# A two-layer mixture kernel on one core: the middle of the kernel in eight groups of two tiles instead of four of four

## The chip, the cores and the metric

The kernel runs as one program on one core of one Trainium2 chip. The metric is the device time of one execution in microseconds, as the median over runs. In profile rows PE is TensorE's matmul stream, PEld its weight loads (they overlap PE), DVE is VectorE, ACT is ScalarE, POOL is GpSimd and SP is SyncE, which here only issues DMAs.

## What is computed

One sequence of 2048 tokens with 128 features goes through four blocks, with a layer norm before each and each result normalised (its mean taken out by centring the weights) and added to x:

```python
# 1. higher-order linear attention, 16 heads of 64
G   = G + k_t (k_t . C_QV);  S_K = S_K + k_t k_t^T;  C_QV = C_QV + q_t v_t^T
o_t = q_t . (S_K @ C_QV - G)
# 2. experts: 2 shared + 8 routed (top 2 by softmax), hidden 256
y = sum_e combine[t, e] * (silu(x @ w1[e].T) * (x @ w3[e].T)) @ w2[e].T
# 3. selective scan, 16 states for each of the 128 features
delta = softplus(x @ W_delta);  decay = exp(delta[:, :, None] * A)
h = h * decay + (delta * x)[:, :, None] * B[:, None, :]
y = sum_n h[:, :, n] * C[:, n]          # then layer norm and @ W_ctx
# 4. feed-forward with 2 of 8 experts chosen for the whole sequence, gelu
```

All of it is float32 in and out. Products that need the precision are done as three fp32r products of upper and lower parts.

## The kernel before

The 2048 tokens are 16 tiles of 128 tokens (`NT`). The order of the work on every engine is written out by hand; semaphores join the engines, and each engine works strictly in its own order.

**Slots.** `attention_slot(s)` for s = 0 to 16 is a software pipeline over the tiles: slot s projects tile s and finishes the attention of tile s-1, and the row statistics of tile s-2 are done on DVE. Products go through a ring of five PSUM banks; a sixth bank (`MISC`) serves the other blocks, and two (`DECAY`) hold the scan's decays.

**Groups.** Four tiles (`GT = 4`, `G = 512` tokens) form a group, `NG = 4`. When a group's rows are there, `expert_group(g)` runs between two slots (after slots 5, 9, 13 and at the end; `EXPERTS_AFTER`): for each of 10 experts PE does two halves of six products of 128 x 512 (L986 to L988) into banks 0 to 3, ACT takes Silu of one result (L1283), DVE multiplies by the other (L1610), and PE does the second layer of the expert before (L967). DVE adds the result, weighted by the router's choice (L1599; the router is `route_choice` and `route_weights`, short DVE steps in the first three experts). A half of expert i+1 waits for the same half of expert i to have been multiplied on DVE. ACT loads the Silu table ahead of a group and the exponential table behind it (L1277, L1284).

**Prepared slots.** In the slot after an expert group (6, 10, 14; `PREPARE_IN`) the group's result is normalised and added to x on DVE (`group_start`, `group_sum`, `group_end`), normalised again on ACT (L1180), transposed on PE (L722), and gives B, C (`bc_product`, L1004) and delta (`z_product`, L1008; three ACT operations; `delta_sum`). The B and C rows go to HBM (`save_bc`) and come back spread over all partitions (`spread`).

**Scan steps.** Step j handles one of 16 states for one group: 64 steps in all. ACT computes the decay (L1158), POOL the drive delta * x * B (L610), DVE the scan along the tokens (L1494), POOL the product with C (L626) and its addition into y (L633), ACT saves the last column as the state (L1166). Four steps run in each of the slots 7 to 15, two in slot 16 and two just behind it (`STEPS`), 40 in all (`EARLY`). The other 24, eight of group 2 and sixteen of group 3, come after the last expert group; there DVE computes the drive as well (L1481), a ring of four buffers is used, and for group 3 PE sums the products in PSUM (L1026).

**Tail.** Norms, the product with W_ctx and the chosen feed-forward, in groups of 512 columns; it starts when y of the last group is copied (L1322).

## Time and profile before

| what | us |
|---|---|
| median of 3 runs (754.5 to 758.11) | 756.09 |
| the profiled execution | 758.03 |
| its span, from first to last instruction | 756.3 |
| TensorE busy | 633.6 |
| VectorE busy | 469.8 |
| ScalarE busy | 315.8 |
| GpSimd busy | 306.3 |

The mean granted TensorE clock is 0.927 of full speed. How to read rows: in a table by stretch the columns are the stretch (us from the span's start), its length, the busy time of PE, PEld, DVE, ACT and POOL with the number of instructions, the granted clock (1.00 is full speed), the share of time in which the DMA engines were busy, and GB/s. In a group of instructions they are line, engine, operation, output and inputs with their shapes, count, then total busy us and mean ns of one, then idle us ahead of them with what ended it. In a timeline they are start and duration in us, engine, line, operation and count, with the idle time ahead in brackets and what ended it. The stages follow one another on PE: slot 0 to 24.93, slots 1 to 5 to 131.36, experts of group 0 to 179.00, slots 6 to 9 to 268.95, experts of group 1 to 316.35, slots 10 to 13 to 410.71, experts of group 2 to 458.06, slots 14 to 16 and the start of the last group to 532.54, experts of group 3 to 580.99, scans to 644.5, tail to 756.3.

### The profile page before, as it was taken

What the parts mean: (1) busy time and instruction counts of PE and PEld (TensorE: products, weight loads), DVE (VectorE), ACT (ScalarE), POOL (GpSimd) and SP (SyncE); (2) the same over time, 40 slices, a digit from 0 to 9 for tenths busy, and PEclk for the clock granted to TensorE, in tenths of its full rate; (3) what the DMA queues carried; (4) which work ended last, traced back from release to release, by engine and by line L of the source; (5) the groups of instructions that cost most, each with busy time, mean ns of one, the idle gap of its engine ahead of it and who ended that gap; (6) DMA issues with size and microseconds to landing.
All of it is one profiled execution on the core that took longest, in us unless ns stands there. A gap on an engine that the chain in (4) does not pass through costs nothing. (4 is left out here: it accounts for less than half of the span.)

```text
span 756.3 us, 16269 instructions
## 1 busy us (share of the span) xinstructions
PE 633.6 (84%) x6464; PEld 533.4 (71%) x6464; DVE 469.8 (62%) x1107; ACT 315.8 (42%) x622; POOL 306.3 (40%) x285
## 2 busy tenths in 40 slices
PE   5999998999999999989999998993897226544994
PEld 4898996888798888958987887883786011333773
DVE  6447434556366665566666658475456888466886
ACT  2543344223555632364556224653322533453451
POOL 3021222001168730075777004677000899231773
PEclk9999999999999999989999999998799559755998
DMA  9300000000334410022544000445300265001000
GB/s 320 112 16 16 13 6 16 1 1 15 89 100 112 115 56 1 1 55 94 119 118 116 13 1 18 108 106 140 137 1 1 44 228 176 1 0 56 1 29 29
DMA packets 34927, 48.77 MB, mean 64 GB/s; under 512 B 3746, under 2 KB 16420, under 8 KB 34468
## 3 DMA queue, kind: packets, MB, share of 16 engines
q1 hardware_dynamic: 34852, 47.73, 22.1%
q8 instruction: 52, 0.85, 0.5%
q14 instruction: 23, 0.19, 0.1%
HBM read 42.21 MB, written 1.31 MB: 58 GB/s over the span
## 5 line engine op out<-in xcount | busy, mean ns | idle before, releaser
L1212 ACT ACTIVATE arena<-bank 128x512 f32<-128x512 f32 x222 | 123.9, 594 | 106.4 <-PE bank L776 48.6
L1283 ACT ACTIVATE arena<-bank 128x512 f32<-128x512 f32 x80 | 47.6, 597 | 126.9 <-PE bank L988 126.1
L1610 DVE TENSOR_TENSOR arena<-bank,arena 128x512 f32<-128x512 f32 x80 | 55.1, 691 | 70.9 <-ACT arena L1283 70.9
L1630 DVE TENSOR_TENSOR arena<-bank,mask 128x512 f32<-128x512 f32 x128 | 79.4, 682 | 19.5 <-PE bank L833 12.7
L585 POOL TENSOR_TENSOR r_rstd<-r_var,neg_half 128x4 f32<-128x4 f32 x12 | 12.8, 1069 | 171.2 <-DVE r_var L1438 170.8
L967 PEld LDWEIGHTS bank<-w2T,arena 128*128 128x128 f32 x640 | 76.9, 191 | 2.8
L967 PE MATMUL bank<-w2T,arena 128*128 128x128 f32 x640 | 77.2, 275 | 0.0
L986 PE MATMUL bank<-arena_r,weights_r 128*128 128x512 f32 x160 | 67.5, 422 | 8.7 <-POOL weights_r L596 3.8
L1640 DVE TENSOR_TENSOR arena<-bank,arena 128x512 f32<-128x512 f32 x28 | 19.4, 692 | 84.5 <-PE bank L790 84.4
L1158 ACT ACTIVATE bank<-delta,negA 128x512 f32<-128x512 f32 x64 | 43.9, 689 | 52.8 <-DVE weights L1494 30.7
L626 POOL TENSOR_TENSOR hc<-hs,bc_ring 128x512 f32<-128x512 f32 x37 | 47.3, 1277 | 41.6 <-DVE hs L1494 41.6
L987 PE MATMUL bank<-arena_r,weights_r 128*128 128x512 f32 x160 | 63.8, 398 | 0.0
L988 PE MATMUL bank<-arena_r,weights_r 128*128 128x512 f32 x160 | 63.7, 398 | 0.0
L1494 DVE TENSOR_TENSOR_SCAN hs<-bank,state,drive 128x512 f32<-128x512 f32 x40 | 50.3, 1276 | 4.6 <-POOL drive L610 4.2
L610 POOL TENSOR_TENSOR drive<-dx,bc_ring 128x512 f32<-128x512 f32 x40 | 51.3, 1283 | 1.5 <-DMA bc_ring<-bc_rows 1.0
L633 POOL TENSOR_TENSOR xT<-xT,hc 128x512 f32<-128x512 f32 x37 | 47.8, 1291 | 0.3
L1599 DVE SCALAR_TENSOR_TENSOR arena<-bank,combine,arena 128x128 f32<-128x128 f32 x128 | 36.0, 345 | 15.7 <-PE bank L967 15.7
L711 POOL TENSOR_TENSOR weights_r<-arena,weights_r 128x512 fp32r<-128x512 f32 x24 | 32.8, 1375 | 22.0 <-DVE weights_r L1848 22.0
L986 PEld LDWEIGHTS bank<-arena_r,weights_r 128*128 128x128 f32 x160 | 31.1, 194 | 14.9 <-issue 5.5
L1026 PE MATMUL bank<-weights,ident 128*128 128x512 f32 x32 | 18.9, 692 | 25.3 <-POOL weights L626 25.1
L626 POOL TENSOR_TENSOR weights<-weights,arena 128x512 f32<-128x512 f32 x24 | 37.4, 1582 | 1.1
L1378 ACT ACTIVATE arena<-bank,b1s 128x512 f32<-128x512 f32 x32 | 22.0, 689 | 34.1 <-PE bank L1122 34.1
(202 smaller groups left out, 1363.4 us busy)
## 6 DMA issues: line engine op xcount, KB each, us to landing
bc_ring<-bc_rows SPq DMA_DIRECT2D x40, 512.0 KB, 4.9
arena<-bc_rows SPq DMA_DIRECT2D x24, 512.0 KB, 6.8
arena<-arena SPq DMA_DIRECT2D x32, 128.0 KB, 4.9
x<-x_dram SPq DMA_DIRECT2D x4, 256.0 KB, 7.5
weights<-w1T_dram SPq DMA_DIRECT2D x1, 1024.0 KB, 5.9
weights<-w3T_dram SPq DMA_DIRECT2D x1, 1024.0 KB, 8.2
w2T<-w2T_dram SPq DMA_DIRECT2D x1, 1024.0 KB, 10.3
arena<-W_dram SPq DMA_DIRECT2D x4, 256.0 KB, 2.8
```

Of the source, the lines that this page charges most:

```text
L610: pool.tensor_tensor(drive_of(j), dx_of(g), bc_of(j)[:, 0], ALU.mult).then_inc(drive_pool, 1)
L626: pool.tensor_tensor(dst, hs_of(j), bc_of(j)[:, 1], ALU.mult).then_inc(hc_done, 1)
L633: pool.tensor_tensor(group_T(g), group_T(g), hc_of(j), ALU.add).then_inc(y_added, 1)
L967: ins = pe.matmul(b[:, k * P:(k + 1) * P], hid[:, i % 2, m, k * P:(k + 1) * P], w2T[:, e, m, :], start=(k == 0 and m == 0 and i != 1), sto ...
L986: pe.matmul(bank[b][:], w_hi[:, e, part_m], xg_hi, start=True, stop=False)
L987: pe.matmul(bank[b][:], w_hi[:, e, part_m], xg_lo, start=False, stop=False)
L988: ins = pe.matmul(bank[b][:], w_lo[:, e, part_m], xg_hi, start=False, stop=True)
L1212: act.activation(dst, bank[bank_of(job)][:], ACT.Copy).then_inc(drained[bank_of(job)], 1)
L1283: act.activation(sil[:, m, :], bank[2 * m][:], ACT.Silu).then_inc(sil_ready, 1)
L1494: dve.tensor_tensor_scan(hs_of(j), bank[DECAY[j % 2]][:], drive_of(j), state[:, n:n + 1], ALU.mult, ALU.add).then_inc(scan_done, 1)
L1610: dve.tensor_tensor(hid[:, i % 2, m, :], bank[2 * m + 1][:], sil[:, m, :], ALU.mult)\
L1630: dve.tensor_tensor(dst, bank[bank_of(job)][:], mask[:], ALU.mult)\
```

## The change

- `GT` becomes 2, `G` 256 and `NG` 8; a new width `W = 512` (`IT = 4` tiles, `NI = 4`) keeps the attention banks, the input norms and the whole tail as they were.
- The expert groups run after slots 3, 5, 7, 9, 11, 13, 15 and at the end, with 256 columns a product. The prepared slots are 4, 6, 8, 10, 12, 14 and 16; in slot 16 the group's transposes and products stand behind `y`. The splits of the expert weights are done in slots 1 to 3 (`SPLIT_IN`) instead of 1 to 5.
- A scan step now takes two states side by side for 256 tokens, 64 steps of 512 columns as before: one drive and one product with C for both, two scans and two decays of 256 columns. Steps start in slot 5, so 48 (`EARLY`) run beside attention and 16 are left behind the last expert group.
- The y sums of the first six groups go into `y_sum` on POOL and are folded into y once a group (`y_fold`); those of the last sixteen steps are summed on PE, two products of 256 columns a step, where before PE did so for the last sixteen and POOL for the eight ahead of them. They are copied by ACT in `y_out`.
- `moe_out` and `x_scan` get buffers of their own.

```diff
+W = 512
+IT = W // P
+NI = NT // IT
+
+GT = 2
 G = GT * P
 NG = NT // GT
...
+NH = NS // 2
...
-STEPS = {s: list(range(PER_SLOT * (s - 7), PER_SLOT * (s - 6))) for s in range(7, NT + 1)}
+STEPS = {s: list(range(PER_SLOT * (s - 5), PER_SLOT * (s - 4))) for s in range(5, NT + 1)}
...
-NSTEP = NG * NS
+NSTEP = NG * NH
+
+LATE = EARLY // NH
...
+SPLIT_IN = {1: range(0, 4), 2: range(4, 7), 3: range(7, NE)}
...
-                pool.tensor_tensor(drive_of(j), dx_of(g), bc_of(j)[:, 0], ALU.mult).then_inc(drive_pool, 1)
+                pool.tensor_tensor(pair(drive_of(j)), dx_twice(g), pair(bc_of(j)[:, 0]), ALU.mult)\
+                    .then_inc(drive_pool, 1)
...
-                pool.tensor_tensor(group_T(g), group_T(g), hc_of(j), ALU.add).then_inc(y_added, 1)
+                pool.tensor_tensor(y_sum[:], y_sum[:], hc_of(j), ALU.add).then_inc(y_added, 1)
+
+            def y_fold(g):
+
+                pool.wait_ge(y_added, NH * g + NH - 1)
+                pool.tensor_tensor(group_T(g), y_sum[:, 0:G], y_sum[:, G:2 * G], ALU.add).then_inc(y_added, 1)
...
-            for j in range(EARLY, (NG - 1) * NS):
-                scan_step(j)
-            for j in range((NG - 1) * NS, NSTEP):
+            for j in range(EARLY, NSTEP):
                 weighted(j)
...
+                if last:
+                    scan_transposes(prepared)
+                    bc_product(prepared)
+                    z_product(prepared)
...
-                            pe.matmul(bank[b][:], w_hi[:, e, part_m], xg_hi, start=True, stop=False)
-                            pe.matmul(bank[b][:], w_hi[:, e, part_m], xg_lo, start=False, stop=False)
-                            ins = pe.matmul(bank[b][:], w_lo[:, e, part_m], xg_hi, start=False, stop=True)
+                            ab = bank[b][:, 0:G]
+                            pe.matmul(ab, w_hi[:, e, part_m], xg_hi, start=True, stop=False)
+                            pe.matmul(ab, w_hi[:, e, part_m], xg_lo, start=False, stop=False)
+                            ins = pe.matmul(ab, w_lo[:, e, part_m], xg_hi, start=False, stop=True)
...
-            for n in range(NS):
-                pe.wait_ge(hc_done, (NG - 1) * NS + n + 1)
-                pe.matmul(bank[0][:], ident[:], hc_of((NG - 1) * NS + n), start=(n == 0), stop=(n == NS - 1),
-                          skip_group_check=True).then_inc(yacc_done, 1)
+            for j in range(EARLY, NSTEP):
+                g, n = j // NH, j % NH
+                pe.wait_ge(hc_done, j + 1)
+                for u in range(2):
+                    ins = pe.matmul(bank[NG - 1 - g][:, 0:G], ident[:], pair(hc_of(j))[:, u],
+                                    start=(n == 0 and u == 0), stop=(n == NH - 1 and u == 1), skip_group_check=True)
+                ins.then_inc(yacc_done, 1)
...
-                act.activation(bank[DECAY[j % 2]][:], delta_of(g), ACT.Exp, scale=negA[:, n:n + 1]).then_inc(decay_ready, 1)
+                for u in range(2):
+                    ins = act.activation(bank[DECAY[j % 2]][:, u * G:(u + 1) * G], delta_of(g), ACT.Exp,
+                                         scale=negA[:, 2 * n + u:2 * n + u + 1])
+                ins.then_inc(decay_ready, 1)
...
+                if last:
+                    behind(0)
+                    copy("o0", o_T[:, 0:W])
+                    copy("o1", o_T[:, W:2 * W])
+                    group_normed(prepared)
+                    y_copy()
+                    scan_input(prepared)
+                    bc_copy(prepared)
+                    behind(1)
+                    row_normed(s - 2)
+                    softplus_terms(prepared)
+                    return
...
-                dve.tensor_tensor_scan(hs_of(j), bank[DECAY[j % 2]][:], drive_of(j),
-                                       state[:, n:n + 1], ALU.mult, ALU.add).then_inc(scan_done, 1)
+                for u in range(2):
+                    dve.tensor_tensor_scan(pair(hs_of(j))[:, u], bank[DECAY[j % 2]][:, u * G:(u + 1) * G],
+                                           pair(drive_of(j))[:, u], state[:, 2 * n + u:2 * n + u + 1],
+                                           ALU.mult, ALU.add).then_inc(scan_done, 1)
...
             row_start(NT - 1)
+            delta_sum(NG - 2)
             scan_step(STEPS[NT + 1][0])
             row_sum(NT - 1)
             scan_step(STEPS[NT + 1][1])
```

## Rows read from the trace of the kernel before

**Rows 1.** Busy time by stretch, all engines.

```profile
64.03:131.36 67.33, 63.11 (x953) 56.44 (x953) 35.86 (x76) 28.32 (x55) 15.97 (x25) 1.00 0.06 14
131.36:179.00 47.64, 47.64 (x289) 42.36 (x289) 25.65 (x68) 13.45 (x22) 1.01 (x1) 0.97 0.00 1
179.00:204.99 25.99, 23.65 (x326) 19.30 (x325) 13.35 (x47) 12.59 (x25) 3.63 (x5) 1.00 0.28 69
204.99:225.72 20.73, 20.73 (x317) 18.64 (x317) 12.19 (x23) 12.04 (x25) 14.03 (x13) 1.00 0.34 99
246.77:268.95 22.18, 21.46 (x321) 19.09 (x321) 14.08 (x24) 12.84 (x28) 16.44 (x15) 1.00 0.41 115
316.35:345.74 29.39, 26.29 (x325) 20.61 (x324) 19.01 (x49) 14.20 (x30) 14.79 (x14) 0.88 0.24 66
410.71:458.06 47.35, 46.49 (x288) 41.41 (x289) 26.59 (x69) 15.22 (x24) 3.55 (x3) 1.00 0.04 12
506.97:532.54 25.57, 11.25 (x182) 9.70 (x181) 14.66 (x26) 9.36 (x21) 18.21 (x18) 0.82 0.54 162
580.99:605.20 24.21, 5.12 (x9) 1.40 (x8) 21.31 (x44) 9.54 (x23) 17.32 (x12) 0.58 0.18 37
605.20:644.50 39.30, 18.91 (x32) 5.60 (x32) 32.31 (x33) 13.71 (x33) 36.77 (x23) 0.78 0.57 193
```

**Rows 2.** Groups of instructions by line and shape.

```profile
L1610 DVE TENSOR_TENSOR arena<-bank,arena 128x512 f32<-128x512 f32 x80 | 55.1, 691 | 70.9 <-ACT arena L1283 70.9
...
L596 POOL TENSOR_TENSOR weights_r<-weights,weights_r 128x256 fp32r<-128x256 f32 x20 | 14.2, 740 | 38.1 <-DVE weights_r L1521 38.1
...
L1264 ACT ACTIVATE y_sb<-bank 128x128 f32<-128x128 f32 x16 | 4.4, 276 | 54.6 <-PE bank L932 54.6
...
L1569 DVE TENSOR_TENSOR hit<-logit,top 128x32 f32<-128x32 f32 x8 | 1.5, 192 | 0.3
```

**Rows 3.** Timeline, first expert group: logits, second layer, two expert starts.

```profile
135.31 1.09 PEld L947 LDWEIGHTS bank<-routerT,xT 128*128 128x128 f32 x8
...
143.69 1.95 PE L967 MATMUL bank<-w2T,arena 128*128 128x128 f32 x16
...
145.39 0.48 PE L986 MATMUL bank<-arena_r,weights_r 128*128 128x512 f32 x1
...
149.91 0.48 PE L986 MATMUL bank<-arena_r,weights_r 128*128 128x512 f32 x1
```

**Rows 4.** Timeline, start of the second expert group.

```profile
270.94 1.28 ACT L1277 ACT_TABLE_LOAD   x1
...
272.24 1.08 ACT L1283 ACTIVATE arena<-bank 128x512 f32<-128x512 f32 x2
...
273.61 0.53 PE L986 MATMUL bank<-arena_r,weights_r 128*128 128x512 f32 x1 [0.88 <-DVE arena L1610]
```

**Rows 5.** Timeline, TensorE in slot 10.

```profile
327.40 0.50 PE L808 MATMUL bank<-Wk_hi,xt_hi 128*128 128x512 f32 x1 [2.07 <-DVE arena L1630]
...
330.59 1.12 PE L722 MATMUL bank<-ident,arena 128*128 128x128 f32 x4 [1.04 <-ACT arena L1180]
```

**Rows 6.** Busy time in slot 10 after these waits.

```profile
331.00:335.70 4.70, 4.70 (x12) 2.34 (x10) 2.73 (x3) 2.99 (x7) 4.18 (x4) 0.50 0.42 95
```

**Rows 7.** Timeline, transposes ahead of the last expert group.

```profile
529.45 1.11 PE L722 MATMUL bank<-ident,xn 128*128 128x128 f32 x4 [8.62 <-ACT xn L1174]
```

**Rows 8.** Timeline, VectorE in the scans after the last expert group.

```profile
608.98 1.66 DVE L1481 TENSOR_TENSOR weights<-dx,arena 128x512 f32<-128x512 f32 x1 [1.41 <-DMA arena<-bc_rows]
...
619.00 1.28 DVE L1494 TENSOR_TENSOR_SCAN weights<-bank,state,weights 128x512 f32<-128x512 f32 x1 [1.25 <-POOL weights L626]
...
625.33 1.27 DVE L1494 TENSOR_TENSOR_SCAN weights<-bank,state,weights 128x512 f32<-128x512 f32 x1
...
627.11 1.27 DVE L1494 TENSOR_TENSOR_SCAN weights<-bank,state,weights 128x512 f32<-128x512 f32 x1
...
637.77 2.45 DVE L1494 TENSOR_TENSOR_SCAN weights<-bank,state,weights 128x512 f32<-128x512 f32 x2
```

More of the change, by code:

```diff
@@ L571, in _ @@
             pool.wait_ge(const_set, 3)
-            for g in range(1, NG):
+            for g in range(1, NI):
                 input_rstd(g)
@@ L1288, in _ @@
             attention_slot(0)
-            for g in range(1, NG):
+            for g in range(1, NI):
                 input_copy(g)
@@ L1687, in attention_slot @@
                     centre(W_ctx[:].unsqueeze(1), 1)
-                if prepared is not None:
+                if prepared is not None and not last:
                     delta_sum(prepared)
```

491 lines of the change are left out of this document (250 added, 241 removed).

## The prediction

> **What bounds the kernel now.** I first cut the span into its stages (busy time by stretch) and asked in each who is never idle. In the expert stretches TensorE (PE) is: 47.64 us busy of 47.64 for the first group, 46.49 of 47.35 for the third [rows 1]. In a plain attention slot with scan steps PE is busy 20.73 of 20.73 us, while VectorE (DVE) has 12.19, ScalarE (ACT) 12.04 and GpSimd (POOL) 14.03 [rows 1]: the forty scan steps that run beside attention cost almost nothing. The slot after an expert group ("prepared slot": its result goes into x and to the scan's inputs) is different: 25.99 and 29.39 us, PE busy 23.65 in the first [rows 1]. After the last expert group nothing covers the scans any more: 24.21 + 39.30 = 63.51 us, in which DVE is busy 53.63 and POOL 54.09 [rows 1], both at a step's pitch. So the change trades this uncovered stretch, bound by DVE and POOL, against stretches bound by PE. The order of reading is: stage table, then the timeline of one expert period, of one expert start, of one prepared slot, and of the last scans.
>
> **Part 1, the uncovered scans: -24.5 us.** Before, 24 steps are left (8 of group 2, 16 of group 3); after, 16, since 48 of 64 fit beside attention (slots 5 to 17). In the steady part a step takes 627.11 - 625.33 = 1.78 us of DVE (drive, then scan) [rows 8]. Two full scans back to back take 2.45 us, so one is worth 1.19 and the next pays a start-up; nothing shows a scan of half width. If it scales with its columns, two halves cost 1.19; if it keeps the start-up that a DVE operation shows (192 ns at 32 columns, 691 at 512 [rows 2]: 1.04 ns a column, 158 ns fixed, about half of it hidden in a queue), 1.27. I take 1.27, so 1.86 us a step. First stretch before: 24.21 = 8 x 1.78 + 10.0, of which DVE is idle 2.9 and 7.1 is four-tile work (last addition, statistics, sums, delta). After: 8 x 1.86 = 14.9, half of 7.1, and 1 us idle: 19.5. Second stretch before: 39.30 = 16 x 1.78 + 10.8; after, 8 x 1.86 = 14.9 and of the 10.8 there go the two waits of 1.41 (transfer) and 1.25 (POOL) [rows 8], about 1.8 in which POOL runs behind (it loses the eight additions into y, which go to PE), and 1.7 by half widths: 4.6 stays, 19.5 in all. Sum 39.0 against 63.5. Bounds: if only the eight steps go and all else stays, 63.5 - 14.2 + 1.3 = 50.6; if the start is covered better, 36. POOL's 54.09 us were 24 products and 8 additions, some 1.6 us each; 16 products make 26 us in 39, under DVE's pitch. ACT now issues two exponentials a step, each half of a 512-column operation of some 0.6 us (two in 1.08 [rows 4]) with its own fixed part; with the state's copy that is about 1.1 us, under 1.86. PE's two short sums per step replace a long one and hide as before.
>
> The Trainium skill ("VectorE: DVE Perf Modes", section "The TRN2 errata — SBUF-src ops pay a fixed extra latency per instruction") says that operations which read SBUF pay a fixed cost per instruction and advises tiles of 512 elements or more; this change halves many tiles to 256. The rows on DVE agree with a fixed part (158 ns), and by that advice everything that is halved should be split as little as possible; it is what the next part adds up.
>
> **Part 2, the expert groups: +26 us.** Four groups become eight with the same number of columns in all, so the ideal is half of 47.4, 23.7 each. What is added per group:
> (a) Start-up of narrow products. A steady expert takes 149.91 - 145.39 = 4.52 us, 1.70 of it the second layer (16 records from 143.69 to 145.39), so 2.82 the twelve products of 512 columns, 228 ns each and 0.09 at the turn [rows 3]. Of 256 columns none is shown: 213 ns at 2.4 GHz would be streaming and 15 the rest, so 107 + 15 = 122 ns if the weight load hides. Upper bounds: eight loads with only 8 moving columns come in 1.09 us, 128 ns a piece after the first [rows 3], and a load's own record is some 190 ns, which would bind if loads did not overlap. I take 122 to 128: an expert costs 0.85 + 1.48 + 0.09 = 2.42 us instead of 2.26, so +1.6 per group (below, were a narrow product exactly half of 228, it is 0).
> (b) The start. In the second group PE begins at 268.95; ACT must finish its exponential, load the Silu table (270.94), and only at 272.24 makes the first Silu, so PE waits 0.88 us until 273.61 although it had 2.73 us of products and 1.05 of logits to do meanwhile [rows 3, 4]. At half width PE has only 1.9 us of cover while the chain shrinks just by the narrower Silu and product (ACT: 276 ns at 128 columns, some 597 at 512, so about 380; DVE 424 [rows 2, 4]) and grows by ACT's second exponential: the next product starts 4.5 us after the group's start instead of 4.66. The wait is 2.5 us. Half of 0.88 was in the 23.7, so +2.0.
> (c) The router's 19 small steps on DVE (192 ns each, barely narrower [rows 2]) now stand between products that PE wants every 1.2 us instead of 2.3. Following the queue, two products come late by 0.1 to 0.3 us: +0.5. The end of the last expert waits 0.3 for its own Silu, where before it was covered: half of that is counted in (b), so 23.7 + 1.6 + 2.0 + 0.5 is 27.8, and following one group through its queues gives 27.2; I take 27.4 for six groups. The first and the last start after a long wait with the table loaded, 25.9 and 26.7. Together 217 (27.1 on average) against 47.64 + 47.40 + 47.35 + 48.45 = 191 (the boundaries in [rows 1]): +26. Bound below: 23.7 each, -1; above: with some 190 ns a product, 62 more.
>
> The Trainium skill ("TensorE: Matmul & The Clock Gate", section "LDWEIGHTS (loading the stationary operand)") gives a weight load as its columns divided by 1.2, in ns: 107 for 128 columns. The second layer's records of 106 ns agree with loads hiding behind 107 ns of streaming; by that rule (a) is at its favourable end, and without it the figures above stand as they are.
>
> **Part 3, the slots 3 to 15: -1 us.** Six prepared slots instead of three, six plain slots that lead into experts instead of three. A prepared slot needs 23.65 - 20.73 = 2.9 us more of PE for four tiles, so 1.45 for two: 22.2. Its stalls of 2.07 (masked b scores late on DVE) and 1.04 (normalised x late on ACT) [rows 5] come from the group's row work on DVE: 19.01 us busy against 14.08 in a slot without it [rows 1], 4.9 us, half of which goes; that is more than 2.07, but m_bias still waits behind a POOL drive. I leave 1.2 us: 23.4 each. Plain slots before experts: 22.18 now with four transposes, 22.0 after. Slot 3 takes over slot 5's ending: weight splits crowd into three slots, the last slot splits three experts on POOL instead of two (2 x 740 ns each [rows 2]), so the first experts wait some 1.5 us longer. 27.4 + 6 x 23.4 + 6 x 22.0 = 299.8, against 67.3 (64.03 to 131.36) + 90.0 (179.00 to 268.95) + 94.4 (316.35 to 410.71) + 48.9 (458.06 to 506.97) = 300.6 [rows 1]. Bounds: 12 better or worse, 1 us a slot.
>
> **Part 4, slot 16: +4.3 us.** This slot has little PE work and a chain: 25.57 us, PE busy 11.25 [rows 1], ending in an 8.62 us wait for the last normalised row [rows 7]. Group 6's preparation is put into it. On DVE's queue delta_sum(6) stands ahead of scan, row_sum(15), scan and row_end(15), which the last experts wait for; it waits in turn for transposes, two products and five ACT operations behind y: 5 x 0.38 + 1.45 + an exponential pair and a row (1.3) = 4.7, less 0.6 of row_start: +4.1. The group's sums ahead of the b scores add 0.7, the narrower start of the experts gives back 0.5. Bounds 0 (if hidden in the row chain) and 7. The queues passed: SP saves group 6's rows and then issues eight spreads, all under the last experts; POOL's y_fold (about 0.74, by its 256-wide row [rows 2]) comes once in eight steps and replaces most of an addition; it has no waiter before the tail.
>
> **Part 5, TensorE's clock: +4 us.** In slot 10, after the two stalls, the granted clock is 0.50 for 331.00 to 335.70 [rows 6], half of 2.4 GHz, and costs about 2.4 us; after the 0.88 us wait it stayed full. Six starts with 2.5 us idle lie between; I take two or three more such episodes of 1.5 to 2 us. Bounds 0 and 20. Norms and the last FFN stay at 512 columns: 0.
>
> **Sum** against the profiled execution's 758.0 us (span 756.3): 758.0 - 24.5 + 26 - 1 + 4.3 + 4 = 766.8. The median of the runs shown, 756.1, is 1.9 lower, so I forecast 765.
>
> **Rivals.** (1) Faster: the group boundary is cheap. Place: the start of each expert group. If DVE and ACT reach the first Silu as early as PE needs it (the scan ahead of it on DVE could drain early, since slots are lighter on DVE after halving), (b) and (c) fall away and a group costs 24.6 on average instead of 27.1: -20, and no clock episodes, -4: 766.8 - 24 - 1.9 = 741. It decides from 27.1 - 8.8/8 = 26.0 us a group, below which the change gains. For it: in the first group, without a scan ahead, PE never waits. Against: with scans ahead it waits in both traced groups though cover is twice as long. Chance 0.28, at 741 to 752. (2) The clock stays low after most starts: some 3 us lost at each of seven groups instead of 4 in all, 765 + 17 = 782; for it 0.50 in rows 6, against it that shorter waits left it full: 0.12. (3) Weight loads bind at 256 columns (190 ns): 765 + 62 = 827; against it the 106 ns records: 0.06. (4) The forecast, 753 to 777: 0.54.
>
> **Chances.** Half a per cent of 756.1 (752.3 to 759.9) is about what a measurement can tell from no change. Below: 0.25 from rival 1. Within: 0.03 of rival 1 and 0.17 of the forecast's lower end, 0.20. Above: 0.55. The range 744 to 788 leaves out a tenth on each side.
>
> **What would show it.** After the last expert group about 39 us until y is copied, DVE's pitch 1.86; if it is 50, part 1 is wrong. Expert stretches near 27 us with a wait of 2 to 3 us before their second expert, products every 0.12 us; 24.6 is rival 1, 0.19 rival 3. Prepared slots near 23.4 with stalls under 1.5. Slot 16 near 30 with DVE idle ahead of delta_sum. Clock 0.5 in short pieces behind group starts. The forecast falls mainly if ACT's chain at the group's start is shorter than I made it.

## The result, and the profile after

| | before | after |
|---|---|---|
| median of 4 runs each, side by side | 755.3 us | 775.97 us (772.48 to 777.36) |
| ratio | | 1.0258, 95% interval 1.0229 to 1.0286 |
| profiled execution | 758.03 us (span 756.3) | 775.08 us (span 773.3) |

The kernel became slower by 2.6%. The forecast was 765 us, slower by 9; the direction was right, the size under half of the measured 20.7 us. The stages, each from its first TensorE (PE) instruction to that of the next stage, in the two profiled executions:

| stage | before | after | forecast | measured |
|---|---|---|---|---|
| slots 0 to 2 | 64.03 | 61.68 | 0 | -2.35 |
| slots 3 to 15 | 300.55 | 307.5 | -1 | +6.9 |
| slot 16 | 25.57 | 28.41 | +4.3 | +2.8 |
| expert groups, with the clock | 190.84 | 223.0 | +30 | +32 |
| uncovered scans | 63.5 | 40.7 | -24.5 | -22.8 |
| tail | 111.8 | 112.0 | 0 | +0.2 |

Two of these differences belong to the execution and not to the change. Slot 0 ended between 22.5 and 25.4 us in all the executions looked at, whichever kernel it was, so -2.35 is no gain. And before's slot 10 had in its profiled execution a piece at half clock [rows 6] that a4, b1 and b3 don't have there (below): 29.39 against 27.2 us. Without the two, slots 3 to 15 cost +9.1 and the whole +21.6, close to the 20.7 of the medians.

Busy time by stretch of the kernel after: slot 3, slot 4, a middle expert group, slot 14 (prepared), slot 15 (plain), the next group, slot 16, and the two halves of the uncovered scans. It answers to [rows 1]; the columns are the same.

```profile
61.68:89.63 27.95, 21.44 (x319) 18.95 (x319) 19.91 (x36) 10.77 (x21) 10.17 (x15) 0.96 0.05 11
115.88:138.77 22.89, 22.32 (x323) 19.18 (x323) 11.27 (x35) 10.83 (x23) 2.99 (x5) 1.00 0.29 69
160.50:188.87 28.37, 25.86 (x207) 25.46 (x206) 17.14 (x56) 11.40 (x26) 3.20 (x3) 0.94 0.10 20
490.15:514.55 24.40, 22.86 (x323) 19.11 (x322) 16.86 (x40) 12.50 (x30) 14.17 (x14) 1.00 0.28 79
514.55:537.19 22.64, 21.67 (x320) 18.80 (x319) 15.07 (x29) 13.54 (x32) 17.47 (x16) 1.00 0.39 103
537.19:565.39 28.20, 25.70 (x205) 25.30 (x205) 17.13 (x56) 11.40 (x26) 3.20 (x3) 0.94 0.09 22
565.39:593.80 28.41, 12.36 (x185) 9.88 (x185) 17.78 (x45) 10.96 (x29) 19.08 (x19) 0.86 0.36 105
620.59:639.81 19.22, 8.77 (x28) 6.30 (x28) 18.97 (x39) 8.63 (x26) 11.81 (x9) 0.64 0.21 41
639.81:661.33 21.52, 13.30 (x45) 8.27 (x44) 17.32 (x27) 8.95 (x27) 14.07 (x10) 0.92 0.45 162
```

Before, PE was busy all of the first group and all but 0.9 us of the third; now 2.5 us of each middle group are idle, and the mean granted clock in it is 0.94. The place is the start. Timeline of all engines at the start of the seventh group (it answers to [rows 4]):

```profile
537.19 0.36 PE L1024 MATMUL bank<-arena_r,weights_r 128*128 128x256 f32 x1
...
538.46 0.87 ACT L1198 ACTIVATE bank<-delta,negA 128x256 f32<-128x256 f32 x2 [0.96 <-DVE hs L1553]
...
539.48 1.28 ACT L1327 ACT_TABLE_LOAD   x1
...
540.77 0.66 ACT L1333 ACTIVATE arena<-bank 128x256 f32<-128x256 f32 x2
...
541.67 0.58 PE L1024 MATMUL bank<-arena_r,weights_r 128*128 128x256 f32 x1 [2.46 <-DVE arena L1670]
```

ScalarE (ACT) waits for the slot's last scan, makes two exponentials for it, copies a state, loads the Silu table and only then makes the first Silu. PE runs out of work at 539.2 and goes on 4.48 us after the group's start. After the wait it comes back at half clock; busy time by stretch up to the wait's end, then 3.8 us, then the rest of the group:

```profile
537.19:541.60 4.41, 2.02 (x16) 1.92 (x16) 1.56 (x4) 3.22 (x7) 2.49 (x2) 0.98 0.15 48
541.60:545.40 3.80, 3.73 (x20) 3.74 (x21) 2.24 (x12) 0.77 (x2) 0.00 (x0) 0.58 0.46 102
545.40:565.39 19.99, 19.95 (x172) 19.64 (x170) 13.33 (x44) 7.41 (x17) 0.71 (x1) 1.00 0.01 2
```

Products follow each other by 0.21 us in the second stretch and by 0.12 in the third. Groups of instructions by line and shape, whole span, for the halved operations; L1670 answers to L1610 in [rows 2]:

```profile
L1670 DVE TENSOR_TENSOR arena<-bank,arena 128x256 f32<-128x256 f32 x160 | 67.3, 424 | 77.9 <-ACT arena L1333 77.5
...
L1553 DVE TENSOR_TENSOR_SCAN hs<-bank,state,drive 128x256 f32<-128x256 f32 x96 | 65.5, 734 | 13.0 <-POOL drive L635 12.3 <-issue 0.4
...
L1333 ACT ACTIVATE arena<-bank 128x256 f32<-128x256 f32 x160 | 60.7, 383 | 130.3 <-PE bank L1026 130.2
L1198 ACT ACTIVATE bank<-delta,negA 128x256 f32<-128x256 f32 x128 | 55.2, 467 | 47.1 <-DVE hs L1553 31.5 <-DVE weights L1553 14.8
```

Timeline of VectorE (DVE) in the steady part of the uncovered scans, as in [rows 8]: drive, two half scans, drive.

```profile
649.42 0.67 DVE L1539 TENSOR_TENSOR weights<-dx,arena 128x512 f32<-128x512 f32 x1
650.00 1.39 DVE L1553 TENSOR_TENSOR_SCAN weights<-bank,state,weights 128x256 f32<-128x256 f32 x2
651.30 0.67 DVE L1539 TENSOR_TENSOR weights<-dx,arena 128x512 f32<-128x512 f32 x1
```

A step takes 651.30 - 649.42 = 1.88 us (forecast 1.86) and covers two states of 256 positions; before, one state of 512 positions took 1.78.

### The profile page after: what moved, and what is told of

Read it like the earlier page. It is cut to its first block and busy times, and to the rows that moved or that the text cites. A ratio compares the mean times of both kernels' runs of the same rounds, so it can differ in the third digit from the quotient of the medians.

```text
span 773.3 us, 18010 instructions
## 1 busy us (share of the span) xinstructions
PE 653.0 (84%) x6992; PEld 577.0 (75%) x6992; DVE 507.6 (66%) x1343; ACT 352.9 (46%) x803; POOL 317.0 (41%) x312
## 3 DMA queue, kind: packets, MB, share of 16 engines
q1 hardware_dynamic: 35044, 47.71, 22.2%
## 5 line engine op out<-in xcount | busy, mean ns | idle before, releaser
L1254 ACT ACTIVATE arena<-bank 128x512 f32<-128x512 f32 x222 | 123.9, 592 | 85.6 <-PE bank L806 39.2
L1333 ACT ACTIVATE arena<-bank 128x256 f32<-128x256 f32 x160 | 60.7, 383 | 130.3 <-PE bank L1026 130.2
L1024 PE MATMUL bank<-arena_r,weights_r 128*128 128x256 f32 x320 | 101.6, 318 | 20.7 <-DVE arena L1670 14.8
L1670 DVE TENSOR_TENSOR arena<-bank,arena 128x256 f32<-128x256 f32 x160 | 67.3, 424 | 77.9 <-ACT arena L1333 77.5
L1026 PE MATMUL bank<-arena_r,weights_r 128*128 128x256 f32 x320 | 94.8, 296 | 0.0
L1025 PE MATMUL bank<-arena_r,weights_r 128*128 128x256 f32 x320 | 94.7, 296 | 0.0
L609 POOL TENSOR_TENSOR r_rstd<-r_var,neg_half 128x2 f32<-128x2 f32 (+1 forms) x16 | 14.4, 898 | 177.0 <-DVE r_var L1496 176.6
L1024 PEld LDWEIGHTS bank<-arena_r,weights_r 128*128 128x128 f32 x320 | 65.5, 205 | 22.3 <-DVE arena L1670 15.4
L1198 ACT ACTIVATE bank<-delta,negA 128x256 f32<-128x256 f32 x128 | 55.2, 467 | 47.1 <-DVE hs L1553 31.5
L1553 DVE TENSOR_TENSOR_SCAN hs<-bank,state,drive 128x256 f32<-128x256 f32 x96 | 65.5, 734 | 13.0 <-POOL drive L635 12.3
L1700 DVE TENSOR_TENSOR arena<-bank,arena 128x512 f32<-128x512 f32 x28 | 19.4, 692 | 70.9 <-PE bank L820 70.9
L1025 PEld LDWEIGHTS bank<-arena_r,weights_r 128*128 128x128 f32 x320 | 65.5, 205 | 0.0
L1026 PEld LDWEIGHTS bank<-arena_r,weights_r 128*128 128x128 f32 x320 | 65.4, 204 | 0.0
L659 POOL TENSOR_TENSOR y_sum<-y_sum,hc 128x512 f32<-128x512 f32 x42 | 53.3, 1270 | 0.9
```

The costliest lines, as they stand in the source:

```text
L1024: pe.matmul(ab, w_hi[:, e, part_m], xg_hi, start=True, stop=False)
L1025: pe.matmul(ab, w_hi[:, e, part_m], xg_lo, start=False, stop=False)
L1026: ins = pe.matmul(ab, w_lo[:, e, part_m], xg_hi, start=False, stop=True)
L1198: ins = act.activation(bank[DECAY[j % 2]][:, u * G:(u + 1) * G], delta_of(g), ACT.Exp, scale=negA[:, 2 * n + u:2 * n + u + 1])
L1254: act.activation(dst, bank[bank_of(job)][:], ACT.Copy).then_inc(drained[bank_of(job)], 1)
L1333: act.activation(sil[:, m, :], bank[2 * m][:, 0:G], ACT.Silu).then_inc(sil_ready, 1)
```

## The experiments

"Group" is an expert group; "prepared" and "plain" slots are as in the prediction. Each ratio is to the kernel before, run on the same chip.

### What the expert groups' extra time is

**a1: the fourth scan step ahead of the slot's last rows.** VectorE and ScalarE; the same edit is b3's, in the kernel before.

```diff
                 if t >= 0:
                     row_end(t)
+                if s in EXPERTS_AFTER:
+                    scans(3)
...
-                scans(3)
+                if s not in EXPERTS_AFTER:
+                    scans(3)
...
                     expert_input(EXPERTS_AFTER[s])
+                    behind(3)
                 if not first:
                     y_copy()
-                behind(3)
+                if s not in EXPERTS_AFTER:
+                    behind(3)
```

> The kernel after with one edit: in the six slots that lead into experts, the slot's fourth scan step (its two exponentials on ScalarE, its two scans on VectorE) is issued ahead of the slot's last rows instead of behind them, so that at the start of the experts ScalarE goes at once to the copies of the expert input, the table load and the Silu. Theory L (the starts of the expert groups are late because ScalarE is behind, and TensorE idles there and comes back at half clock): the first product that waits for the input halves comes about 2 us earlier in each of the six starts, the granted clock there rises, and the time falls by 12 to 20 us, to about 756 to 764. Rival N (the groups are dear because a product of 256 columns costs more than half of one of 512, and the start is set by VectorE and the gathers): no change within 2 us. Rival B (the earlier step only pushes back rows that TensorE waits for in the slot): the slots before experts grow by 1 to 2 us each, and the time rises by up to 8 us.

Measured: 756.37 us, ratio 1.0012 (0.9988 to 1.0035). One reordering gives back 19.6 us, all that the change cost. The six middle groups take 24.9 us on average instead of 28.3, and the slots ahead of them are no longer (slot 3, which the edit doesn't touch, took 29.5 us in a1, a2 and c1 and 27.95 in the kernel after and b2). Timeline of the same start as above, in a1:

```profile
521.50 0.36 PE L1024 MATMUL bank<-arena_r,weights_r 128*128 128x256 f32 x1
...
521.85 1.28 ACT L1329 ACT_TABLE_LOAD   x1
...
523.14 0.66 ACT L1335 ACTIVATE arena<-bank 128x256 f32<-128x256 f32 x2
...
524.04 0.39 PE L1024 MATMUL bank<-arena_r,weights_r 128*128 128x256 f32 x1 [0.52 <-DVE arena L1672]
```

The table load starts 0.35 us after the group instead of 2.3, PE waits 0.52 us instead of 2.46, and products go on at 0.12 us: after this short wait the granted clock is 1.00. Theory L holds: the order of ScalarE's queue at the start sets the wait. Rivals N and B fall.

**a2 and a3: no table loads in the experts**, in the kernel after and in the kernel before. The Silu of the experts is left out; a Copy stands in its place.

```diff
-                act.preload_act_table(ACT.Silu)
...
-                        act.activation(sil[:, m, :], bank[2 * m][:, 0:G], ACT.Silu).then_inc(sil_ready, 1)
-                act.preload_act_table_set("natural_log_exp_and_others")
+                        act.activation(sil[:, m, :], bank[2 * m][:, 0:G], ACT.Copy).then_inc(sil_ready, 1)
```

> The kernel after without the two table switches of each expert group: the Silu is replaced by a Copy, so the Silu of the experts is left out. Theory L: the load of the Silu table lies on the path to the first product on the hidden values in each of eight groups; without it the start wait falls by about 1.3 us and the half clock behind it mostly goes, in all 1.5 to 3 us per group, 10 to 20 us: about 756 to 766. Rival N (the start is set by VectorE's part of the input or by the products): under 3 us.

> The kernel before without the two table switches of each expert group: the Silu is replaced by a Copy, so the Silu of the experts is left out. Four groups instead of eight, so by theory L half of what the same edit gives the kernel after: 4 to 8 us, and the gap between the two kernels narrows from 20 us by 6 to 12 us. Rival N: both fall by the same, under 3 us, and the gap stays at 20 us.

Measured: a2 765.36 us, a3 753.45 us, against 775.97 and 755.7 without the edit: 10.6 and 2.2 us, so the gap narrows by 8. The middle groups fall to 25.4 us in a2 (from 28.3) and the third group to 46.3 in a3 (from 47.4). a2's groups gave 18 us; part came back, as prepared slots took 25.3 to 25.7 us instead of 24.4 and slot 16 30.9 instead of 28.4. The loads are not gone but moved: the traces show 18 of them in a2 and in the kernel after, 10 in a3 and before. The line taken out behind a group loaded one set for exponential and logarithm; now ScalarE loads a table ahead of the logarithm in each prepared slot and another ahead of the next exponential. Timeline of a2, ScalarE and PE, at the end of slot 14 and the start of slot 15:

```profile
500.90 1.28 ACT L1244 ACT_TABLE_LOAD   x1
...
503.69 1.16 PE L848 MATMUL bank<-arena 64*128 64x128 f32 x16 [0.65 <-ACT arena L1254]
...
507.69 1.28 ACT L1198 ACT_TABLE_LOAD   x1
```

ScalarE's last copies of the slot stand behind the first load, and PE waits 0.65 to 1.0 us for one of them in each such slot from 6 on; in slot 16 its wait for the last normalised row is 11.95 us instead of 9.51. So a2 shows what the load costs at a group's start (3 us with the clock), not what a kernel without the loads would gain.

**b2: sixteen idle products while PE waits**, in the six middle groups of the kernel after.

```diff
                         logits(g)
+                        if 0 < g < NG - 1:
+                            pe.wait_ge(drained[4], USES[GT * (g + 1) + 1, 4])
+                            for _ in range(16):
+                                pe.matmul(bank[4][:, 0:G], w1_hi[:, ORDER[0], 0:P], xg_hi, start=True, stop=True,
+                                          skip_group_check=True)
```

> The kernel after with 16 products of 256 columns, that no one reads, put on TensorE ahead of its wait for the expert input in the six middle groups (into a bank that is free there). Theory C (the half clock behind the start comes from TensorE's idle time): the granted clock stays up at the start of the experts, and the products behind the wait run at 0.12 instead of 0.21 us: 1.3 to 2 us a group saved, 8 to 12 us in all, less what the fillers themselves delay (0 if they end before the input is there, at most 2 us each): 764 to 772. Rival (the clock falls for another reason, or the pace there is set by evictions): no change, or slower by up to 6 us.

Measured: 766.45 us, ratio 1.0162 (1.0133 to 1.019), 9.5 us under the kernel after. Busy time of b2 up to the first product behind the wait and behind it, seventh group:

```profile
531.20:535.68 4.48, 4.02 (x34) 3.82 (x33) 1.63 (x4) 3.23 (x7) 2.54 (x2) 1.00 0.15 46
535.68:538.03 2.35, 2.35 (x21) 2.35 (x21) 2.02 (x10) 0.77 (x2) 0.00 (x0) 1.00 0.66 154
```

The first product on the next expert's input comes at 4.48 us as in the kernel after, but the clock is 1.00, and a group takes 26.8 us. So the 28.3 us are: 24.9 with a prompt ScalarE (a1), 1.9 for the longer wait, 1.5 for the half clock behind it. Filling the wait with products that no one reads buys back the clock alone.

**b1: narrow products alone.** In the kernel before each product of the first expert layer is split.

```diff
-                            pe.matmul(bank[b][:], w_hi[:, e, part_m], xg_hi, start=True, stop=False)
-                            pe.matmul(bank[b][:], w_hi[:, e, part_m], xg_lo, start=False, stop=False)
-                            ins = pe.matmul(bank[b][:], w_lo[:, e, part_m], xg_hi, start=False, stop=True)
+                            for c in (slice(0, 256), slice(256, 512)):
+                                pe.matmul(bank[b][:, c], w_hi[:, e, part_m], xg_hi[:, c], start=(c.start == 0), stop=False,
+                                          skip_group_check=True)
...
```

> The kernel before with each product of the first expert layer (the three that are summed for each half of each weight) written as two of 256 columns; groups, evictions and all else as before. 40 experts x 12 products become 24 each: it measures what the narrow product costs by itself. Theory N (a narrow product has a fixed cost): at 122 to 128 ns a narrow product against 228 ns a wide one, 480 x 0.016 to 0.028 = 8 to 13 us slower. Theory H (what binds a narrow product is its weights' load, at about 107 ns of its own, hidden only in part): 480 x 0 to 0.01 = 0 to 5 us slower. Rival W (weight loads come to lie bare): 30 us or more slower.

Measured: 759.72 us, ratio 1.0085 (1.0052 to 1.0118), 4.4 us. Timeline of PE in b1: the first product of two steady experts.

```profile
301.36 0.36 PE L987 MATMUL bank<-arena_r,weights_r 128*128 128x256 f32 x1
301.56 0.28 PE L989 MATMUL bank<-arena_r,weights_r 128*128 128x256 f32 x1
301.68 0.28 PE L991 MATMUL bank<-arena_r,weights_r 128*128 128x256 f32 x1
...
306.02 0.36 PE L987 MATMUL bank<-arena_r,weights_r 128*128 128x256 f32 x1
```

An expert of 24 narrow products takes 4.66 us against 4.52 for twelve wide ones [rows 3]: 0.12 us a narrow product, 0.114 for half of a wide one. Twice the kernel after's steady expert, 2.33 us, is 4.66 as well. So narrow products cost 40 x 0.14 = 5.6 us of the 32, an estimate that lies a little above b1's 4.4. The time is in theory H's range; its interval (3.9 to 8.9 us) only touches N's 8 to 13, and W is ruled out. What theory H says of the cause is not shown: a product that follows at 0.12 us could be held by its own 256 columns as well as by its weights' load.

**b3: the edit of a1 in the kernel before.**

> The kernel before with the edit of the run a1: the fourth scan step of the slots that lead into experts is issued ahead of the slot's last rows. Theory L: the same lateness is there three times instead of six, in groups that have twice the work per start; 2 to 8 us faster, 747 to 753. Rival N: no change.

Measured: 753.87 us, ratio 0.9982 (0.9964 to 1.0). The second and third group take 46.3 us instead of 47.4: a wide group hides all but 1.1 us of the same lateness. The gain of 1.4 us is at the edge of what can be told from none, and under the 2 to 8 us expected by theory L.

### What the scans gave

**a4: sums on TensorE alone**, and **b4: a4 with b3's edit.** On GpSimd the uncovered steps only weight; PE sums what they leave, and VectorE adds the sum of steps 40 to 47 in once.

```diff
-            for j in range(EARLY, (NG - 1) * NS):
-                scan_step(j)
-            for j in range((NG - 1) * NS, NSTEP):
+            y_add(EARLY - 1)
+            for j in range(EARLY, NSTEP):
                 weighted(j)
...
-            for n in range(NS):
-                pe.wait_ge(hc_done, (NG - 1) * NS + n + 1)
-                pe.matmul(bank[0][:], ident[:], hc_of((NG - 1) * NS + n), start=(n == 0), stop=(n == NS - 1),
+            for j in range(EARLY, NSTEP):
+                late_part = j < (NG - 1) * NS
...
+                pe.wait_ge(hc_done, j + 1)
+                pe.matmul(bank[1 if late_part else 0][:], ident[:], hc_of(j), start=(j == first_j),
...
```

> The kernel before with one part of the change alone: the y products of the uncovered steps before the last group (40 to 47) are summed on TensorE in a bank of their own and folded in by one addition, instead of each being added on GpSimd. Width of a step, groups and all else as before. Theory: the steps of that stretch are set by GpSimd's multiply and add with the port that it shares with VectorE, and lose 0.2 to 0.5 us each: 1 to 4 us faster, 751 to 754. Rival (VectorE's scan at 1.27 us with its waits sets these steps, and GpSimd keeps up): no change within 1 us, so that all of the 23 us that the scans gave came from the pairing of states.

> The kernel before with both the edit of a4 (sums of steps 40 to 47 on TensorE) and that of b3 (early fourth step). They lie in stages that don't touch, so theory: the sum of the two, 3 to 12 us faster than before, 743 to 752. Rival: one of them gives nothing, and the time is that of the other.

Measured: a4 752.27 us, ratio 0.9953 (0.9925 to 0.9981); b4 750.41 us, ratio 0.9942 (0.992 to 0.9964). The sums give about 3.4 us, and in b4 the two gains add up. From the start of the last group to the end of the span takes 219.0 us in a4 and 220.6 in b4, against 223.8 before and 224.0 in b3. So some 4 of the 22.8 us that the scans gave are the sums. The other 19 are left for the smaller groups with their paired states, which leave 16 uncovered steps instead of 24 and half the group work around them; that part was not run alone.

### What the attention slots' extra time is

**c1: the first scan step behind the masked b scores**, on top of a1.

```diff
-                scans(0)
                 if prepared is not None:
                     group_end(prepared)
                 if not first:
                     for n in range(4):
                         masked(f"b{n}", b_T[:, n * W:(n + 1) * W])
+                scans(0)
```

> The kernel of a1 with one more edit: in each slot VectorE takes the first scan step behind the four masked b scores instead of ahead of them. Theory S (the six prepared slots and the six slots before experts are dear, 24.4 and 22.6 us against the 23.4 and 22.0 of the prediction, because TensorE's key product waits 0.7 to 1.0 us for a masked score that stands behind a pair of half scans on VectorE): these waits go, 0.7 to 1.0 us in twelve slots, 6 to 12 us faster than a1, 744 to 750. Rival P (the same products then wait for something else, or a second step that has moved close to the first now holds back rows, so that the slots stay as long): within 2 us of a1's 756.

Measured: 789.25 us, ratio 1.0444: 33 us slower than a1. Theory S was wrong, and so was rival P in size. Timeline of c1 in prepared slot 12, ScalarE, PE and VectorE:

```profile
430.94 1.23 DVE L1612 SCALAR_TENSOR_TENSOR m_bias<-m_mv,m_rstd 128x2 f32<-128x2 f32 x1 [0.82 <-POOL m_rstd L614]
...
432.10 2.47 DVE L1692 TENSOR_TENSOR arena<-bank,mask 128x512 f32<-128x512 f32 x4
...
434.49 1.38 DVE L1555 TENSOR_TENSOR_SCAN hs<-bank,state,drive 128x256 f32<-128x256 f32 x2
...
435.98 0.87 ACT L1198 ACTIVATE bank<-delta,negA 128x256 f32<-128x256 f32 x2 [6.12 <-DVE hs L1555]
...
438.76 0.47 PE L752 MATMUL bank<-ident,x_scan 128*128 128x128 f32 x1 [4.08 <-ACT x_scan L1222]
```

The masked scores start no earlier, because m_bias stands ahead of them and waits for GpSimd (POOL). The scan is late now, and ScalarE, whose queue holds the exponentials behind that scan ahead of its copies, stands for 6.12 us; PE waits 4.08 us for the normalised rows behind them. A prepared slot takes 29 to 30 us instead of 24.4, a plain one 24 instead of 22.6.

**d3: c3 with ScalarE's work behind the first scan after the copies of k0 and k1.**

```diff
                 copy("q1", q_T[odd][:, W:2 * W])
-                behind(0)
                 copy("k0", k_tok[:, 0:W])
                 copy("k1", k_tok[:, W:2 * W])
+                behind(0)
```

> The kernel of c3 with one more edit: ScalarE takes the work behind the first scan (two exponentials, the copy of the state) after the copies of k0 and k1 instead of ahead of them. Theory V (c1 and c3 were slow because ScalarE's queue waits 6 us at that work for VectorE's scan, and TensorE behind it for the copies and for the normalised rows): most of c3's loss goes, from 781 to 745 to 757. Rival W (the first scan itself comes too late for the steps after it, on VectorE or GpSimd): 770 or more.

Measured: 769.52 us against 781.11 for c3. A third of the loss went: prepared slots fell from 29 or 30 to 27 or 28 us, PE's waits for the normalised rows from 21.0 to 16.2 us in all, but 9.6 us of waits for VectorE's state addition, which now stands behind the crowded scans, took the place of 1.6. So ScalarE's queue (theory V) and the lateness of the scan itself (W) both have a part. The run doesn't say which is the larger, because `behind(0)` still stands ahead of the normalised rows (`group_normed`). Timeline of ScalarE in slot 12 of d3:

```profile
421.83 0.87 ACT L1198 ACTIVATE bank<-delta,negA 128x256 f32<-128x256 f32 x2 [1.56 <-DVE hs L1555]
...
422.74 0.86 ACT L1222 ACTIVATE x_scan<-x,m_bias,m_rstd 128x128 f32<-128x128 f32 x2
```

The rows come 13.8 us after the slot's start, against 11.2 in a1 and 14.7 in c1. Of the 16.2 us of waits for them, 3.4 are there in c2 as well; the other 12.8 are still this queue's. Of the two places tried, the scan is better off ahead of the masked scores, in both kernels (c4 below).

**c2: the weight splits in slots 1 and 2, the centring of w2T in slot 3**, on top of a1; and **c3: c1 and c2 together.**

```diff
-SPLIT_IN = {1: range(0, 4), 2: range(4, 7), 3: range(7, NE)}
+SPLIT_IN = {1: range(0, 4), 2: range(4, NE)}
...
                 if t >= 0:
                     row_end(t)
+                if s == 3:
+                    centre(w2T[:].rearrange("p e m d -> p (e m) d"), 2 * NE)
...
-                elif s == 2:
-                    centre(w2T[:].rearrange("p e m d -> p (e m) d"), 2 * NE)
```

> The kernel of a1 with one more edit: the weight splits of the first expert layer lie in slots 1 and 2 alone (four experts and six), and the centring of w2T goes from the end of slot 2 into the gap of 6 us that VectorE has in slot 3. Theory: slot 3's two waits (4.6 us for the last split weights at the start of the experts, 1.9 us for a state addition behind the centring) go: 5 to 6.5 us faster than a1, 750 to 751.5; slots 1 and 2 stay at 18.4 and 20.7 us. Rival: the splits then hold up VectorE's or GpSimd's row work in slot 2 or 3 and half of it or more comes back.

> The kernel after with all three edits: the early fourth step (a1), the first scan step behind the masked scores (c1), the splits in slots 1 and 2 (c2). They act in stages that don't touch: theory, a1 less the gains of c1 and c2, 738 to 746, faster than the kernel before by 1.2 to 2.3%. Rival P (see c1): 750.

Measured: c2 748.87 us, ratio 0.9894 (0.9862 to 0.9926), 7.5 us under a1; c3 781.11 us, c1 less 8: the two edits add up, but the 738 to 746 expected of c3 rested on theory S and fell with it. PE's waits (who waited for whom: us in total, times, longest) in slot 3 of the kernel after, then in slot 3 and the first group of c2:

```profile
PE bank L1024 <- POOL weights_r L621: 4.6, 1, 4.6
PE bank L863 <- DVE arena L1700: 1.9, 1, 1.9
```

```profile
PE bank L1024 <- DVE arena L1672: 0.6, 1, 0.6
PE bank L863 <- DVE arena L1702: 0.4, 1, 0.4
```

Slot 3 fell to 21.86 us, and slots 1 and 2 stayed at 18.4 and 20.7.

**d1: the group's turn on GpSimd**, on top of c2.

```diff
                 n = j % NH
                 weighted(j)
+                if ahead is not None:
+                    delta_x(ahead)
+                    if ahead * NH < EARLY:
+                        drive_step(ahead * NH)
                 if n >= 2:
                     y_add(j - 1)
...
-                    scan_step(j)
+                    scan_step(j, g if i == 3 else None)
...
-                if g is not None:
+                if g is not None and len(steps) < 4:
```

> The kernel of c2 with one more edit, on GpSimd alone: where a group's steps end and the next group's begin (in the prepared slots), delta times x of the next group and its first drive are issued right after the last weighting, ahead of the last two additions into y_sum and of y_fold. In c2 the first scans of the slots that lead into experts wait 2.45 us for that drive, and the masked b scores and TensorE's key product behind them 0.96 us. Theory T (the change adds group turns: GpSimd's fold and additions stand ahead of the next group's first drive): that wait goes in six slots, which shorten from 22.6 to about 21.7: 3 to 6 us faster than c2, 743 to 746. Rival U (the scores wait for something else): 748 to 750, slots of 22.6 as before.

Measured: 744.76 us, ratio 0.9841 (0.9817 to 0.9865), 4.1 under c2: the time that theory T gave, but not from where it said. Timeline of c2 at the turn: the last weighting, two additions, the fold, the new group's product and drive on GpSimd; the scan on VectorE that waits for it; the key product on PE.

```profile
421.68 1.28 POOL L652 TENSOR_TENSOR hc<-hs,bc_ring 128x512 f32<-128x512 f32 x1 [4.42 <-DVE hs L1555]
...
422.91 2.69 POOL L659 TENSOR_TENSOR y_sum<-y_sum,hc 128x512 f32<-128x512 f32 x2
...
425.67 0.73 POOL L664 TENSOR_TENSOR xT<-y_sum 128x256 f32<-128x256 f32 x1
...
426.36 0.73 POOL L626 TENSOR_TENSOR dx<-delta,xT 128x256 f32<-128x256 f32 x1
...
427.17 1.27 POOL L635 TENSOR_TENSOR drive<-dx,bc_ring 128x512 f32<-128x512 f32 x1
...
428.52 1.39 DVE L1555 TENSOR_TENSOR_SCAN hs<-bank,state,drive 128x256 f32<-128x256 f32 x2 [2.45 <-POOL drive L635]
...
430.55 0.50 PE L838 MATMUL bank<-Wk_hi,xt_hi 128*128 128x512 f32 x1 [0.96 <-DVE arena L1692]
```

In d1 both waits are gone from these slots. Waits of PE in slot 11 of d1 and at the group behind it, then the start of that group:

```profile
PE bank L969 <- DVE arena L1706: 1.2, 1, 1.2
PE bank L1028 <- DVE arena L1696: 0.8, 1, 0.8
```

```profile
367.71 1.28 ACT L1333 ACT_TABLE_LOAD   x1
...
368.15 0.35 PE L1028 MATMUL bank<-arena_r,weights_r 128*128 128x256 f32 x1 [0.76 <-DVE arena L1696]
```

Two other waits for VectorE took their place: 0 to 1.2 us for a state addition, and 0.76 us for the masked a scores, just ahead of the group's first product. The plain slots from 7 to 15 take 22.2 to 23.2 us, 22.6 on average as before. The groups behind them take 24.39 us instead of 24.86: the table load is under way before PE starts, and no wait is left inside the group. In part this is the same wait on the other side of the boundary; slot and group together fall from 47.5 to 47.0 us. Five such pairs make 2.5 of the 4.1 us. Where the rest lies is not shown: d1's profiled execution has a slot 0 that is 2.0 us shorter than c2's, but slot 0 varies so between executions of any kernel.

**d2: the kernel before with the same mending** (b4, with the splits of slot 5 moved into slots 3 and 4).

```diff
+SPLIT_IN = {1: range(0, 2), 2: range(2, 4), 3: range(4, 7), 4: range(7, NE)}
...
-                    upper_parts(2 * s - 2)
-                    upper_parts(2 * s - 1)
+                for i in SPLIT_IN.get(s, ()):
+                    upper_parts(i)
...
```

> The kernel of b4 (before, sums of steps 40 to 47 on TensorE, early fourth step) with the weight splits of slot 5 done in slots 3 and 4 (2, 2, 3, 3 experts instead of two in each of five): what c2 does for the kernel after, done for the kernel before. b4 waits 3.8 us for the last split at the start of the first experts. Theory: 2.5 to 4 us faster than b4, 746 to 748. If c2 and d1 are at or above this, the change is worth nothing once both kernels have their orders mended; if they lie 4 us or more under it, it is worth that.

Measured: 747.37 us, ratio 0.9877 (0.9852 to 0.9903). Slot 5 fell from 25.2 to 22.0 us.

**c4: b4 with c1's edit.**

> The kernel of b4 (before, with sums of steps 40 to 47 on TensorE and the early fourth step) with the first scan step behind the masked scores as in c1. By theory S the kernel before has the same wait: 2.1 us in three prepared slots (0 to 2.1 of it to win) and 0.5 us in some plain ones, so 2 to 8 us faster than b4, 742 to 748. Rival P: within 2 us of b4's 750. The gap between c4 and c3 says whether the change, with its orders mended, is worth anything over before with the same mending.

Measured: 770.95 us, ratio 1.0211, 20 us slower than b4 and far from the 742 to 748 of theory S. The kernel before suffers from a late first scan as well.

## Why the prediction was off

The change cost 20.7 us where 9 were forecast. The step that failed is part 3, the slots 3 to 15, and next to it the size of part 5, the clock. The late start that a1 mends was in the forecast, in part 2.

- **Part 1, the scans**: the mechanism held, 40.7 us against 39.0, the step 1.88 against 1.86. A half scan takes 734 ns, a full one 1.27 us [rows 8]; the end with a start-up was the right one. The 1.7 us more lie in the second stretch: 21.5 against 19.5.
- **Part 2, the expert groups, a little too dear**: the start was right in mechanism and size, 4.48 us against 4.5, wait 2.46 against 2.5, with the causes named (exponentials, then the table). The fixed cost of narrow products was at the favourable end of its bounds, 0.12 us (b1): an expert takes 2.33 us, not 2.42. The page of the Trainium skill "TensorE: Matmul & The Clock Gate" (section "LDWEIGHTS (loading the stationary operand)") gives 107 ns for a load of 128 columns. Products at 120 ns in a row, with load records of 190 ns, agree with loads that hide. By b2, where the clock stays up, a group takes 26.8 us against the 27.4 of this part, which makes it +23 and not +26.
- **Part 5, the clock, mis-sized**: two or three episodes of 1.5 to 2 us were assumed; all six middle starts had one, 1.5 us each by b2, some 9 us instead of 4. That is the frequency of rival 2 at half of its price. Parts 2 and 5 together were 30 and measured 32; that they come so close is luck, as one was 3 too high and the other 5 too low.
- **Part 3, slots 3 to 15, is the step that failed**: -1 forecast, +6.9 in the traces and +9.1 without before's episode, which the prediction had left in its sum for the kernel before. The term "23.4 each" for a prepared slot measured 24.4 in five of six (22.9 in slot 4, which has no scan steps). PE is busy 22.86 us instead of 22.2, and it waits 1.5 us, not 1.2. The forecast halved all that a prepared slot adds to PE. But the products for B and C and for delta take PE 0.55 and 0.63 us each at 256 columns (from their start to the next product's), together 0.2 more than half of the 0.98 and 0.95 before; the other 0.4 or so of busy time goes with the waits, as the products just ahead of each of the three have longer records, and doesn't halve either. The term "22.0" for a plain slot measured 22.5 to 22.6 in five of six, with a wait of 1.0 us that the new group turns bring (d1 removes that wait, though not the slot's time). Prepared slots make 4.5 us of the miss, plain ones 2.6, slot 3 0.6 (27.95 against 27.4). "Bounds 1 us a slot" held these; taking the middle did not.
- **Part 4, slot 16**: +2.8 against +4.3.
- **The numbers**: the range (744 to 788) holds 776, so does the 753 to 777 of the forecast itself, and "slower" had 0.55. The rival "the boundary is cheap" (741) is not what this kernel does, but its mechanism was right in its condition: when ScalarE reaches the Silu in time (a1), the middle groups take 24.9 us and the clock stays up. Its price was 24 us, a1 measured 19.6.
- What the prediction took from the Trainium skill ("VectorE: DVE Perf Modes", section "The TRN2 errata — SBUF-src ops pay a fixed extra latency per instruction"), a fixed cost of each operation, pointed the right way: 424 ns at 256 columns against 691 at 512 leaves 157 ns that don't halve. But VectorE is not what binds in the groups; what cost the time there was the order of one queue.

What was not settled: how c1's loss divides between ScalarE's queue and the late scan (d3), and where some 1.5 us of d1's gain lie. Both kernels with their orders mended are within 0.4% of each other (d2 747.4 against c2 748.9 and d1 744.8; the intervals of d1 and d2 overlap), so the groups of two tiles are worth little or nothing, and what they lost lay in orders that no longer fitted. Two things are not even in this comparison: d1 has one edit more, and d2 has taken over the change's sums on TensorE, worth about 3.4 us by a4. d1 is the fastest kernel of the study, 1.6% under before.

## What to carry to other kernels

When the work between two hand-overs is halved, the chain at the hand-over isn't: look for what each engine still has in its queue when the next stage begins, and move that ahead first; here one scan step of an order written for longer groups cost 20 us. Where TensorE stands idle at such a place, price the work behind the wait at the half clock that the trace shows after a like wait, and at every such place, not at a few. And before moving an operation on one engine, list the other engines' instructions that wait for it in order: a scan moved back by 4.4 us on VectorE (from 7.0 us after the start of a prepared slot in c2 to 11.4 in c1) cost such a slot some 5 us, in part through ScalarE's queue.

## What the runs showed of the hardware

- After 2.46 us of idle time TensorE's granted clock was 0.55 to 0.63 on average over the next 3.8 us (half of 2.4 GHz for most of it) at each of the six middle starts; after 0.52 us (a1) and 1.04 us (a2) it stayed at 1.00, and with 2.16 us of unread products in the gap (b2) too.
- A wait of 2.07 us, with a second of 0.5 to 1.3 us some 3 us later, did not always do it: slots 10 and 14 of the kernel before and of its variants a3, a4, b1, b3, b4 and d2 all have the two, and of these fourteen slots seven ran at 1.00 throughout and seven at a mean of 0.88 to 0.94.
- Products of 256 columns in fp32r with a weight load each follow at 0.12 us, though the load's own record is 0.19 us long: the loads' records overlap each other and the products.
- A half-wide scan (734 ns) costs 58% of a full one, and a half-wide ScalarE operation out of PSUM (383 ns) 64% of one of 597.
- Taking out the line that loads the set for exponential and logarithm removed no load (a2, a3): one of 1.28 us came ahead of each logarithm and one ahead of the next exponential.
